# The gated rounds of a four-layer graph network: gate products by row with wide matmuls, and gates ahead of the closing network

## Chip, cores, metric

One core of one Trainium2 chip. The metric is the device time of one execution in microseconds (us), the median of several runs.

## What is computed

A stack of four graph layers over 6250 nodes and 100,000 edges that are sorted by target; each layer is followed by a residual sum and a layer norm. The change bears on the third one, a gated network of five rounds with a closing network of two layers; the second and fourth feed and follow it.

```python
# third layer, _L2_gnn_ref; S = 256, L = 5
h = jnp.pad(x, ((0, 0), (0, s - x.shape[-1])))
def step(h, Wl):
    m = h @ Wl
    agg = jax.ops.segment_sum(m[src], dst, num_segments=n)
    gi = agg @ w_ih.T + b_ih
    gh = h @ w_hh.T + b_hh
    ir, iz, in_ = jnp.split(gi, 3, axis=-1)
    hr, hz, hn = jnp.split(gh, 3, axis=-1)
    r = jax.nn.sigmoid(ir + hr)
    z = jax.nn.sigmoid(iz + hz)
    ng = jnp.tanh(in_ + r * hn)
    return ((1.0 - z) * ng + z * h, None)
h, _ = jax.lax.scan(step, h, W)
y = jax.nn.relu(jnp.concatenate([h, x], axis=-1) @ l0_w.T + l0_b)
y = jax.nn.relu(y @ l1_w.T + l1_b)
# then x = layernorm(x + y)
```

## The kernel before

**Tiles and chunks.** Nodes lie in 50 tiles of 125. Edges lie in 832 chunks of 128 slots (the last ones padding). Every gather layer, and every gated round, walks the same 832 chunks: GpSimd issues one indirect DMA for each chunk (`gather_rows`, L600), which brings 128 rows of a table in DRAM into one of 32 ring slots `rows`. A row of the state table has 256 floats. TensorE multiplies a chunk's rows by its one-hot matrix (`sum_half`, L648), VectorE adds the product to the sums `agg` of the chunk's tile (`add_half`, L671) and builds the one-hot matrices three halves ahead (`build_onehots`, L654). The unit is a half: 4 chunks, 8 halves in a turn of 32 chunks. ScalarE copies chunk indices from `rec` into `idx` (`stage_next`, L589) seven halves ahead, after it has seen `S.summed`, TensorE's counter of finished halves. So GpSimd can be at most 28 chunks ahead of TensorE.

**Gates.** 16 chunks (4 halves, numbered n = 0 to 3) make one place, and with each place goes the gate work of one tile, three places late (`LAG`). In a gated round (`layer2`) the state and the sums lie by column: 128 features on the partitions, nodes along the free dimension, so a product over 256 features takes two weights and each gate output takes two halves. Per tile TensorE does 24 matmuls of 125 columns (L1218): r and the state's share of n at n = 0, the sums' share of n and z at n = 1. ScalarE takes the sigmoids and tanh with the bias by partition (L1342 to L1355) and clears the sums (L1351). VectorE forms u at n = 0 and 1 (L1425, L1427, L1432) and the new state at n = 2 (L1438 to L1440). At n = 3 TensorE transposes the new state into rows (L1266), ScalarE copies them out (L1371), and SyncE stores them to the table of the next round (L1172). GpSimd waits for all stores (`stored`) before the next round, and fills the time with 34 scatters of late edge records (L624; 32 of them after the last round).

**Last round.** `last_body` has the closing network in addition: at n = 3 the first layer of tile p (`hid_ps`, L1321), and in the place after it, as the step "one back", the second layer (L1286, n = 0), residual and norm on VectorE (L1471 to L711 at n = 0, L721 and L722 at n = 1), a transpose (L1294, n = 2) and the projections for the last layer (L1299 to L1302, n = 3), which ScalarE copies out (L1402, L1405). Within each n the steps of the tile one back stand ahead of the gate steps.

Each engine runs its program in the order of the code, so a wait holds everything behind it. Each fp32 matmul is two instructions in the trace. The order of the steps of one tile, written by hand:

```python
for n in range(4):
    if turn.chunks():
        sum_half(pe, K, S, prod, turn, 4 * b + n, STATE, False)
    if n == 0 and back is not None:
        pe.wait_ge(hid_ok, turn.place_in_round(b, 1) + 1)
```

## Time and profile before

| | us |
|---|---|
| median of 3 runs | 10783.39 (10778.54 to 10784.75) |
| the profiled execution | 10784.13 |
| its span, first to last instruction | 10782.3 |
| busy: TensorE / VectorE / ScalarE / GpSimd | 6271.5 / 5463.8 / 2414.9 / 8042.6 |

GpSimd's busy share is 75% of the span and nearly flat over it. The five gated rounds take 4136 to 9677 us of the span: each has 832 gathers of some 1065 us and then its scatters. Busy time of TensorE is modelled for overlapping instructions: what one costs is read from the distance between starts, and the granted clock tells which of two levels (1.2 or 2.4 GHz) it had.

### The profile page before, as it was taken

To read this page: it belongs to the slowest core of one execution; us is meant where nothing else is said; L and a number is where in the kernel's file an instruction comes from. 1 tells how busy PE (TensorE), PEld (TensorE's weight loads), DVE (VectorE), ACT (ScalarE), POOL (GpSimd) and SP (SyncE) were. 2 spreads that over 40 slices of the span, in tenths; PEclk is the share of its full clock that TensorE was granted. 3 is DMA by queue.
4 is the path that set the end of the run, shared out by engine and by line. 5 is a ranking of instruction groups with operands and counts; after the bars stand their busy time and mean duration, and the time that the engine had idled before them with its cause. 6 is when DMAs were issued, how large, how long until landed. Compare 5 with 4: busy or idle time off the path is not lost. (4 is left out here: it accounts for less than half of the span.)

```text
span 10782.3 us, 166095 instructions
## 1 busy us (share of the span) xinstructions
PE 6271.5 (58%) x41988; PEld 5716.6 (53%) x41989; DVE 5463.8 (51%) x13530; ACT 2414.9 (22%) x7942; POOL 8042.6 (75%) x8248
## 2 busy tenths in 40 slices
PE   0000000455544445777677767776777688879998
PEld 0000000333333334777677767776777688878887
DVE  8886000444434443555455545554555456656665
ACT  0000000111123331111111111111111133336665
POOL 3777777777777777777777777777777777777776
PEclk9999999766655557889788879888989899989999
DMA  2000000222332224333433343334333433342223
GB/s 65 2 2 2 11 16 7 78 78 77 74 74 59 59 58 83 108 109 108 95 109 109 109 94 109 109 108 94 109 109 109 94 108 109 109 89 63 62 62 54
DMA packets 443219, 829.89 MB, mean 77 GB/s; under 512 B 179829, under 2 KB 260694, under 8 KB 442430
## 3 DMA queue, kind: packets, MB, share of 16 engines
q0 software_dynamic: 329728, 718.19, 27.2%
q1 hardware_dynamic: 113339, 109.86, 3.5%
q8 instruction: 72, 1.18, 0.0%
q14 instruction: 80, 0.66, 0.0%
HBM read 739.73 MB, written 87.77 MB: 77 GB/s over the span
## 5 line engine op out<-in xcount | busy, mean ns | idle before, releaser
L600 POOL DMA_INDIRECT rows<-state_table,idx x4160 | 4059.9, 976 | 1277.2 <-issue 1253.8
L671 DVE TENSOR_TENSOR agg<-agg,l_prod 128x250 f32 (+2 forms) x5824 | 2218.1, 381 | 3306.9 <-PE l_prod L648 1697.9
L648 PE MATMUL l_prod<-onehot,rows 128*128 128x125 f32 x16640 | 2557.2, 317 | 1218.7 <-DMA rows<-state_table,idx 603.7
L648 PEld LDWEIGHTS l_prod<-onehot,rows 128*128 128x128 f32 x16640 | 2376.6, 228 | 1362.2 <-DVE agg L671 1041.6
L645 PE MATMUL l_prod<-rows,onehot 128*125 128x130 f32 (+1 forms) x3328 | 759.6, 403 | 2124.9 <-DMA rows<-in_x_dram,idx 1573.7
L645 PEld LDWEIGHTS l_prod<-rows,onehot 128*125 128x125 f32 x3328 | 664.0, 296 | 2199.1 <-issue 1854.7
L298 POOL DMA_INDIRECT slots_table<-rec_stage,row_stage x784 | 824.7, 1052 | 382.4 <-issue 241.4
L654 DVE TENSOR_TENSOR onehot<-iota_row,rec 128x500 f32<-128x500 f32 x1465 | 986.7, 674 | 40.2 <-PEq L109 39.5
L1603 POOL DMA_INDIRECT l_gathered<-xcol_table,l_idx x832 | 798.8, 960 | 268.2 <-issue 233.8
L600 POOL DMA_INDIRECT rows<-rel_table,idx x832 | 791.9, 952 | 262.6 <-issue 250.8
L600 POOL DMA_INDIRECT rows<-in_x_dram,idx x832 | 797.5, 959 | 254.1 <-issue 246.5
L307 POOL DMA_INDIRECT slots_table<-rec_stage,row_stage x528 | 505.5, 957 | 168.0 <-issue 167.7
L1218 PE MATMUL l_rh<-state,w_hh_t 128*128 x4000 | 555.4, 284 | 0.0
L1218 PE MATMUL l_nz<-agg,w_comb 128*128 x4000 | 528.8, 275 | 0.0
L1218 PEld LDWEIGHTS l_rh<-state,w_hh_t 128*128 128x128 f32 x4000 | 520.1, 202 | 0.0
L1218 PEld LDWEIGHTS l_nz<-agg,w_comb 128*128 128x128 f32 x4000 | 487.5, 192 | 0.0
L589 ACT CAST idx<-rec 128x4 int32 (+1 forms) x1407 | 271.8, 194 | 944.6 <-PE l_prod L645 492.6
L907 DVE COPY rec<-rec 128x48 f32<-128x48 f32 x1 | 0.2, 217 | 899.3 <-PEq L109 899.3
L1342 ACT ACTIVATE l_gr<-l_rh,b_rz 128x125 f32<-128x125 f32 x250 | 91.6, 366 | 1289.2 <-PE l_rh L1218 1288.6
L1218 PE MATMUL l_rh<-agg,w_comb 128*128 x2000 | 357.2, 308 | 8.3 <-DVE agg L671 8.2
L1371 ACT COPY l_row<-l_trs 125x256 f32<-125x256 f32 x200 | 74.4, 372 | 1187.1 <-PE l_trs L1266 1187.1
L365 PE MATMUL count_ps<-hist,before 128*128 128x50 f32 x4 | 1.3, 434 | 575.2 <-DVEq L405 575.2
(271 smaller groups left out, 9466.4 us busy)
## 6 DMA issues: line engine op xcount, KB each, us to landing
rows<-state_table,idx POOLq DMA_INDIRECT x4160
rel_table<-l_relrow SPq DMA_DIRECT2D x50, 500.0 KB
state_table<-l_row SPq DMA_DIRECT2D x200, 125.0 KB
slots_table<-rec_stage,row_stage POOLq DMA_INDIRECT x1312
rows<-in_x_dram,idx POOLq DMA_INDIRECT x832
rows<-rel_table,idx POOLq DMA_INDIRECT x832
l_gathered<-xcol_table,l_idx POOLq DMA_INDIRECT x832
slots_table<-fill SPq DMA_DIRECT2D x8, 936.0 KB, 41.4
```

Of the source, the lines that this page charges most:

```text
L298: pool.indirect_dma_start(out=T["slots1"], out_offset=bass.IndirectOffsetOnAxis(ap=row_stage[:, r:r + 1], axis=0), in_=rec1_stage[:, r, :] ...
L307: pool.indirect_dma_start(out=T["slots2"], out_offset=bass.IndirectOffsetOnAxis(ap=row_stage[:, r:r + 1], axis=0), in_=rec2_stage[:, r, :] ...
L589: act.copy(K["idx"][:, q * STAGE:(q + 1) * STAGE], K["rec"][:, turn.column(more, STAGE), word])\
L600: pool.indirect_dma_start(out=K["rows"][:, r, 0:width], out_offset=None, in_=table, in_offset=bass.IndirectOffsetOnAxis(ap=K["idx"][:, r:r ...
L645: last = pe.matmul(p[0:LANES, 0:width], oh, K["rows"][:, r, 0:width], start=True, stop=True)
L648: last = pe.matmul(p[:, s * SLOT:s * SLOT + LANES], K["rows"][:, r, s * D:(s + 1) * D], oh, start=True, stop=True)
L654: dve.tensor_tensor(K["onehot"][:, q], K["iota_row"][:, None, 0:LANES].to_broadcast([128, HALF, LANES]), K["rec"][:, cols, 1:2].to_broadca ...
L671: dve.tensor_tensor(into, into, of, ALU.add).then_inc(S.added, 1)
L1218: last = pe.matmul(b[:, s, 0:LANES], weight[:, n % 2, out], of[n % 2], start=(n == 0), stop=(n == len(pairs) - 1))
L1342: act.activation(gr[:, 0, 0:LANES], r_b[:, 0, 0:LANES], ACT.Sigmoid, bias=K["b_rz"][:, 0:1])
L1371: act.copy(row[:, odd, :], trs[0:LANES, 0:STATE]).then_inc(row_ok, 1)
L1603: pool.indirect_dma_start(out=gathered[:, q, k * D:(k + 1) * D], out_offset=None, in_=T["xcol"], in_offset=bass.IndirectOffsetOnAxis(ap=id ...
```

## The change

- The state and the sums lie by row: 125 nodes on the partitions, 256 features along the free dimension. `sum_half` does one matmul of 256 columns for a chunk (it did two of 125).
- A tile's state and sums are turned into columns just before the products: two copies on ScalarE into `v_rows`, four transposes on TensorE (L1241 of the new file), one copy of 500 columns into `vt`. These are at n = 0.
- The products are wide and all at n = 1: five matmuls of 512 columns for r and z, the bias being the fifth with a row of ones, then twice three of 256 columns for n. All of VectorE's u is at n = 1 too, and waits for the last of the products. One sigmoid over 512 columns and one tanh over 256 replace two each.
- The new state comes out by row into `row` and is stored from there: no transposes and no copy ahead of the store.
- In the last round the gate steps stand ahead of the steps of the tile one back. The first layer of the closing network moves from n = 3 of its own place to n = 0 of the next one, with its inputs by three transposes at n = 3 (L1303 of the new file); the second layer moves to n = 1, the residual to n = 1, the norm to n = 2, its transpose to n = 3.
- The second layer drops a transpose and keeps its state by row; biases are loaded as rows of one partition; some buffers share memory (`xs` and `colrow` with the raw weight, `vt` with its transpose), so SyncE waits for `wt_ok` once ahead of the last round.

```diff
--- before.py
+++ after.py
...
-def sum_half(pe, K, S, prod, turn, h, width, by_row, scaled=None):
+def sum_half(pe, K, S, prod, turn, h, width, scaled=None):
...
-        if by_row:
-            last = pe.matmul(p[0:LANES, 0:width], oh, K["rows"][:, r, 0:width], start=True, stop=True)
-        else:
-            for s in range(2):
-                last = pe.matmul(p[:, s * SLOT:s * SLOT + LANES], K["rows"][:, r, s * D:(s + 1) * D], oh,
-                                 start=True, stop=True)
+        last = pe.matmul(p[0:LANES, 0:width], oh, K["rows"][:, r, 0:width], start=True, stop=True)
...
@@ layer1: PE, then ACT
-                        if n == 2 and turn.has(b):
...
-                            pe.transpose(tr[:, 0:LANES], x2[:, (b + 1) % 2, :], K["ident"][0:LANES, 0:LANES])\
-                                .then_inc(tr_ok, 1)
...
-                            act.wait_ge(tr_ok, turn.place(b) + 1)
-                            act.copy(state[:, bass.ds(now, LANES)], tr[:, 0:LANES]).then_inc(kept, 1)
+                            act.wait_ge(x2_ok, turn.place(b) + 1)
+                            act.copy(state[0:LANES, bass.ds(now, D)], x2[:, (b + 1) % 2, :]).then_inc(kept, 1)
...
@@ layer2, PE: gates
+            def product(out, at, width, pairs, bias):
+
+                for n, (v, weight) in enumerate(pairs):
+                    pe.matmul(out, vt[:, v, 0:LANES], weight[:, v % 2, at:at + width], start=(n == 0), stop=False)
+                return pe.matmul(out, K["ones"][0:1, 0:LANES], b_row[:, bias:bias + width], start=False, stop=True)
...
                 if n == 0:
...
-                    pe.wait_ge(S.added, turn.chunk(b * GROUP) + CREDIT)
-                    product(r_b, 0, [(w_comb, sums), (w_comb, sums), (w_hh, old), (w_hh, old)])
-                    product(h_b, 2, [(w_hh, old), (w_hh, old)]).then_inc(rh_ps, 1)
+                    pe.wait_ge(v_ok, place + 1)
+                    for k in range(4):
+                        last = pe.transpose(vt_ps[:, k, 0:LANES], v_rows[:, k * D:(k + 1) * D],
+                                            K["ident"][0:LANES, 0:LANES])
+                    last.then_inc(vt_ps_ok, 1)
                 if n == 1:
-                    product(n_b, 2, [(w_comb, sums), (w_comb, sums)])
-                    product(z_b, 1, [(w_comb, sums), (w_comb, sums), (w_hh, old), (w_hh, old)]).then_inc(nz_ps, 1)
+                    pe.wait_ge(vt_ok, place + 1)
+                    product(rz_ps[0:LANES, 0:RZ], 0, RZ, [(0, w_comb), (1, w_comb), (2, w_hh), (3, w_hh)], 0)\
+                        .then_inc(rz_ps_ok, 1)
+                    product(nn_ps[0:LANES, STATE:RZ], RZ, STATE, [(2, w_hh), (3, w_hh)], GATES)
+                    product(nn_ps[0:LANES, 0:STATE], RZ, STATE, [(0, w_comb), (1, w_comb)], RZ).then_inc(nn_ps_ok, 1)
...
@@ layer2, PE: last_body
+                        if now is not None:
+                            gates(turn, n, b, now, LAST)
                         if n == 0 and back is not None:
+                            pe.wait_ge(last_ok, turn.place_in_round(b, 1) + 1)
+                            if turn.has(b, 2):
+                                pe.wait_ge(proj_ok, turn.place_in_round(b, 1))
+                            for s in range(2):
+                                for k in range(3):
+                                    last = pe.matmul(hid_ps[:, s, 0:LANES], K["l0_t"][:, k, s * 128:(s + 1) * 128],
+                                                     last_t[:, k, 0:LANES], start=(k == 0), stop=(k == 2))
+                            last.then_inc(hid_ps_ok, 1)
+                        if n == 1 and back is not None:
                             pe.wait_ge(hid_ok, turn.place_in_round(b, 1) + 1)
...
-                        if n == 2 and back is not None:
+                        if n == 3 and back is not None:
                             pe.wait_ge(x3_ok, turn.place_in_round(b, 1) + 1)
...
+                        if n == 3 and now is not None:
...
+                            pe.wait_ge(new_ok, turn.place(b) + 1)
+                            for k, v in enumerate((row[:, odd, 0:D], row[:, odd, D:STATE], xs[:, odd, :])):
+                                last = pe.transpose(vt_ps[:, k, 0:LANES], v, K["ident"][0:LANES, 0:LANES])
+                            last.then_inc(last_ps_ok, 1)
...
@@ layer2, ACT: gate
                 if n == 0:
...
+                    act.copy(halved(v_rows[:, STATE:2 * STATE]), tile_rows(state, col))
+                    act.wait_ge(S.added, turn.chunk(b * GROUP) + CREDIT)
+                    act.sem_inc(passed, 1)
+                    act.copy(halved(v_rows[:, 0:STATE]), tile_rows(agg, col)).then_inc(v_ok, 1)
+                    act.wait_ge(vt_ps_ok, place + 1)
+                    act.copy(vt[:, :, 0:LANES], vt_ps[:, :, 0:LANES]).then_inc(vt_ok, 1)
...
@@ layer2, DVE: gate
-                    dve.wait_ge(r_ok, place + 1)
...
                 if n == 1:
...
+                    dve.wait_ge(rz_ok, place + 1)
+                    dve.wait_ge(nn_ps_ok, place + 1)
+                    dve.tensor_tensor(u[:], nn_ps[0:LANES, STATE:RZ], gates_rz[:, 0:STATE], ALU.mult)\
+                        .then_inc(u_step, 1)
...
@@ layer2, DVE: last_body
+                        if now is not None:
+                            gate(turn, n, b, now, True)
-                        if n == 0 and turn.has(b, 1):
+                        if n == 1 and turn.has(b, 1):
                             step = Steps(dve, y_step, turn.place_in_round(b, 1) * 2)
...
-                        if n == 1 and turn.has(b, 1):
+                        if n == 2 and turn.has(b, 1):
...
                             norm.scaled(dve, x3[:, 1 - odd, :], y[:], turn.place_in_round(b, 1)).then_inc(x3_ok, 1)
-                        if now is not None:
-                            gate(turn, n, b, now)
```

**TensorE in the last round, one tile.** Before, from the gate products at n = 0 (`l_rh` and `l_nz` are the banks of r, h and n, z; `l_trs` takes transposes and the second layer):

```order
L1218 MATMUL l_rh<-agg,w_comb 128x125 x2
L1218 MATMUL l_rh<-state,w_hh_t 128x125 x6
L648 MATMUL l_prod<-onehot,rows 128x125 x8
L1218 MATMUL l_nz<-agg,w_comb 128x125 x6
L1218 MATMUL l_nz<-state,w_hh_t 128x125 x2
L1218 MATMUL l_nz<-agg,w_comb 128x125 x2
L1218 MATMUL l_nz<-state,w_hh_t 128x125 x2
L1313 MATMUL l_trs<-ident,l_xs 128x125
L648 MATMUL l_prod<-onehot,rows 128x125 x8
L1294 MATMUL l_trs<-ident,l_x 128x125
L648 MATMUL l_prod<-onehot,rows 128x125 x8
L1299 MATMUL l_rest<-l_w_edge,l_x3t 125x128
```

Now, from n = 1 on (`l_rz_ps` and `l_nn_ps` are the banks of r, z and of n; `l_x` is the normed tile one back; `l_w_raw` holds the residual input):

```order
L1214 MATMUL l_rz_ps<-w_comb,l_vt 125x512 x2
L1214 MATMUL l_rz_ps<-w_hh_t,l_vt 125x512 x2
L1215 MATMUL l_rz_ps<-b_row,ones 125x512
L1214 MATMUL l_nn_ps<-w_hh_t,l_vt 125x256 x2
L1215 MATMUL l_nn_ps<-b_row,ones 125x256
L1214 MATMUL l_nn_ps<-w_comb,l_vt 125x256 x2
L1215 MATMUL l_nn_ps<-b_row,ones 125x256
L1290 MATMUL l_rest<-l_t,l_hid 125x128 x2
L644 MATMUL l_prod<-rows,onehot 125x256 x8
L1295 MATMUL l_rest<-ident,l_x 128x125
L1303 MATMUL l_trs<-ident,l_row 128x125 x2
L1303 MATMUL l_trs<-ident,l_w_raw 128x125
```

The products stand in one piece behind the half of n = 1, the second layer behind them, and the transposes of the tile one back and of this tile stand together behind the half of n = 3, where before only the normed tile's one stood, behind the half of n = 2.

**VectorE in the last round, one tile.** Before, from the end of the half of n = 0 to the end of that of n = 1 (`l_y` is the tile one back):

```order
L654 TENSOR_TENSOR onehot<-iota_row,rec 128x500
L1471 TENSOR_TENSOR l_y<-l_trs,l_b 125x128
L1472 SCALAR_TENSOR_TENSOR l_y<-l_y,l_xs 125x128
L709 BN_STATS l_stats<-l_y 125x6
L711 BN_AGGR l_mean_var<-l_stats 125x2
L1425 SCALAR_TENSOR_TENSOR l_u<-l_rh,b_n,l_gr 128x125
L1427 SCALAR_TENSOR_TENSOR l_u<-l_rh,b_n,l_gr 128x125
L539 TENSOR_LOAD chunk_col
...
L654 TENSOR_TENSOR onehot<-iota_row,rec 128x500
L721 RECIPROCAL l_rstd<-l_std 125x1
L722 TENSOR_SCALAR l_x<-l_y,l_mean_var,l_rstd 125x128
L1432 TENSOR_TENSOR l_u<-l_u,l_nz 128x2x125
```

Now, from u at n = 1 to the norm at n = 2 (the four adds of the half lie between):

```order
L1408 TENSOR_TENSOR l_u<-l_nn_ps,l_rz 125x256
L1411 TENSOR_TENSOR l_u<-l_u,l_nn_ps 125x256
L1451 TENSOR_TENSOR l_y<-l_rest,l_b 125x128
L1452 SCALAR_TENSOR_TENSOR l_y<-l_y,l_w_raw 125x128
L704 BN_STATS l_stats<-l_y 125x6
L706 BN_AGGR l_mean_var<-l_stats 125x2
...
L649 TENSOR_TENSOR onehot<-iota_row,rec 128x500
...
L1415 TENSOR_TENSOR l_dd<-state,l_u 125x256
L1416 TENSOR_TENSOR l_dd<-l_dd,l_rz 125x256
L1419 TENSOR_TENSOR l_row<-l_dd,l_u 125x256
L716 RECIPROCAL l_rstd<-l_std 125x1
L717 TENSOR_SCALAR l_x<-l_y,l_mean_var,l_rstd 125x128
```

The steps of the tile one back moved one half later, behind u, and the norm's last step (L717) stands behind the three steps of the new state.

## Rows read from the trace of the kernel before

**Rows 1.** Groups over the whole span: busy us, mean ns, then idle before and what ended it.

```profile
L600 POOL DMA_INDIRECT rows<-state_table,idx x4160 | 4059.9, 976 | 1277.2 <-issue 1253.8 <-ACT idx L589 13.1 <-ACT idx L580 10.3
...
L600 POOL DMA_INDIRECT rows<-rel_table,idx x832 | 791.9, 952 | 262.6 <-issue 250.8 <-ACT idx L580 9.4 <-ACT idx L589 2.4
```

**Rows 2.** Groups of GpSimd in the last gated round, 8570 to 9636 us.

```profile
L600 POOL DMA_INDIRECT rows<-state_table,idx x832 | 812.3, 976 | 253.5 <-issue 250.7 <-ACT idx L589 2.7
```

**Rows 3.** Timeline of GpSimd, third gated round: start us, us, instruction, idle before.

```profile
6807.60 0.95 POOL L600 DMA_INDIRECT rows<-state_table,idx  x1 [0.30 <-issue]
...
6811.35 1.25 POOL L600 DMA_INDIRECT rows<-state_table,idx  x1 [0.30 <-issue]
```

**Rows 4.** Timeline of VectorE, the same stretch.

```profile
6811.11 0.67 DVE L654 TENSOR_TENSOR onehot<-iota_row,rec 128x500 f32<-128x500 f32 x1
```

**Rows 5.** Timeline of TensorE, the same stretch.

```profile
6810.40 2.04 PE L648 MATMUL l_prod<-onehot,rows 128*128 128x125 f32 x16 [1.27 <-DMA rows<-state_table,idx]
```

**Rows 6.** Timeline of TensorE, last gated round, one tile.

```profile
9105.14 3.31 PE L648 MATMUL l_prod<-onehot,rows 128*128 128x125 f32 x16 [1.30 <-DMA rows<-state_table,idx]
...
9110.99 1.95 PE L648 MATMUL l_prod<-onehot,rows 128*128 128x125 f32 x16
9112.78 0.60 PE L1286 MATMUL l_trs<-l_t,l_hid 128*125 128x128 f32 x4
```

**Rows 7.** Timeline of VectorE, the same round.

```profile
9122.66 0.15 DVE L721 RECIPROCAL l_rstd<-l_std 125x1 f32<-125x1 f32 x1
9122.85 0.35 DVE L722 TENSOR_SCALAR l_x<-l_y,l_mean_var,l_rstd 125x128 f32<-125x128 f32 x1
...
9123.70 2.07 DVE L671 TENSOR_TENSOR agg<-agg,l_prod 128x250 f32 x4 [0.19 <-issue]
9125.69 0.67 DVE L654 TENSOR_TENSOR onehot<-iota_row,rec 128x500 f32<-128x500 f32 x1
...
9127.18 0.42 DVE L1440 TENSOR_TENSOR l_new<-l_dd,l_ng 128x250 f32<-128x250 f32 x1
...
9136.29 0.28 DVE L1471 TENSOR_TENSOR l_y<-l_trs,l_b 125x128 f32<-125x128 f32 x1
...
9137.38 0.18 DVE L711 BATCH_NORM_AGGREGATE l_mean_var<-l_stats 125x2 f32<-125x6 f32 x1 [0.15 <-DVE l_stats L709]
```

**Rows 8.** Stretches of that tile: us, busy by engine, granted clock (PEclk), DMA.

```profile
9102.40:9105.60 3.20, 0.90 (x7) 0.60 (x6) 2.62 (x8) 1.39 (x7) 2.59 (x3) 1.00 0.40 114
9105.80:9109.00 3.20, 3.20 (x16) 2.98 (x16) 2.22 (x6) 0.00 (x0) 2.41 (x3) 0.50 0.29 82
```

**Rows 9.** Timeline of TensorE as the second gated round begins (matmuls of 384 columns).

```profile
5253.16 1.45 PE L1233 MATMUL l_rest<-w_ih_t,l_w_t 128*128 128x384 f32 x4
5254.45 1.95 PE L648 MATMUL l_prod<-onehot,rows 128*128 128x125 f32 x16
```

**Rows 10.** Timeline of TensorE at the end of the last gated round.

```profile
9652.78 3.75 PE L648 MATMUL l_prod<-onehot,rows 128*128 128x125 f32 x16 [4.62 <-issue]
...
9681.63 0.47 PE L1294 MATMUL l_trs<-ident,l_x 125*128 125x125 f32 x1 [2.36 <-DVE l_x L722]
9682.62 0.79 PE L1299 MATMUL l_rest<-l_w_edge,l_x3t 128*125 128x128 f32 x2 [0.52 <-ACT state L1389]
```

**Rows 11.** Timeline of GpSimd at the end of the last gated round.

```profile
9634.85 0.94 POOL L600 DMA_INDIRECT rows<-state_table,idx  x1 [0.30 <-issue]
...
9691.65 0.97 POOL L1603 DMA_INDIRECT l_gathered<-xcol_table,l_idx  x1 [14.64 <-ACT l_idx L1686]
```

**Rows 12.** Timeline of ScalarE, the last copy of that round.

```profile
9685.12 0.27 ACT L1405 COPY l_colrow<-l_rest 125x128 f32<-125x128 f32 x1
```

**Rows 13.** Timeline of SyncE's queue at the end of the first gated round.

```profile
5227.65 14.61 SPq L1172 DMA_DIRECT2D state_table<-l_row  x2
```

**Rows 14.** Timeline of GpSimd, the same end.

```profile
5245.72 0.98 POOL L600 DMA_INDIRECT rows<-state_table,idx  x1 [0.30 <-issue]
```

185 lines of the change are left out of this document (70 added, 115 removed).

## The prediction

> **What bounds the kernel now.** I read the groups first. GpSimd issues 4160 gathers of the state table, 976 ns each with 0.3 us between them, and what ended its idle time is "issue", its own next instruction, in all but 23 of 1277 us [rows 1]. So nobody delays the gathers: a gated round lasts as long as GpSimd takes for them. In the last round that is (812.3 + 253.5) / 832 = 1.281 us a chunk, and a place of 16 chunks takes 20.5 us [rows 2]. All gate work hides below that pace while its loop of one tile closes within 20.5 us, or while the delay it builds up stays below the lead of GpSimd: seven halves, 28 chunks, 28 x 1.281 = 36 us. The lead that counts is smaller, since ScalarE stages indices between its gate steps; I put it at 24 us, the half of n = 2 being staged some 10 us late behind the tanh.
>
> Then the ends of the rounds. After the first gated round the last store of a tile is issued at 5227.65 + 14.61 = 5242.3 us [rows 13], and the next round's first gather is at 5245.72 without a wait [rows 14]. The last round is different: its last half starts on TensorE at 9652.78 [rows 10], though its last gather was issued at 9634.85 [rows 11]. That is 17.9 us, where the middle of a round shows 6810.40 - 6807.60 = 2.8 us [rows 3, 5]; so TensorE already ends 15 us behind. The last projection is copied at 9685.12 + 0.27 [rows 12], and GpSimd stands idle for 14.64 us until 9691.65 [rows 11]. This chain, not the scatters, sets the end there.
>
> **Part 1, the sums.** A half is 16 instructions and takes 9112.78 - 9110.99 = 1.79 us, 0.112 us each [rows 6]. Afterwards it is 8 instructions of 256 columns. Four of 384 columns take 5254.45 - 5253.16 = 1.29 us, 0.84 ns a column [rows 9]; 256 columns are 0.215 and 512 are 0.43 us. A half becomes 1.72 us. Gain 0.07 us, all of it under cover of GpSimd: nothing.
>
> **Part 2, the products.** Before 48 instructions x 0.112 = 5.4 us a tile, cut in two. Now 10 x 0.43 + 12 x 0.215 = 6.9 us in one piece, plus four transposes at 0.11 each. In rounds 1 to 4 the chain behind the products is: u 0.9 us, four adds 2.0, one-hot and new state 1.9, the next adds 2.0. It closes before the next place comes, and TensorE has some 14.4 of 20.5 us of work. Cost: nothing, covered by GpSimd's pace.
>
> **Part 3, the last round.** Here the same engine order becomes a loop. I start it at the half of n = 1, t = 0. TensorE: half 1.7, products 6.9, so t = 8.6. VectorE waits for the last product (0.3 us of latency, an estimate from the transpose of 0.47 us [rows 10], of which some 0.2 is its turn in the queue), makes u in two steps of 0.42 like L1440 [rows 7], 0.9 us, and the steps of the tile one back in 9137.38 + 0.18 - 9136.29 = 1.27 [rows 7]: t = 11.1. Then the adds of the half of n = 2, with 0.2 for the loads of their columns and 9125.69 - 9123.70 = 2.0 [rows 7]; from the start of the one-hot to the end of the new state 9127.18 + 0.42 - 9125.69 = 1.9 [rows 7]; the norm 9122.85 + 0.35 - 9122.66 = 0.54 [rows 7]: t = 15.75. TensorE has done its other two halves by t = 12.6 and stands for 3.2 us at the transpose of the tile one back. From that transpose to the projection is 9682.62 - 9681.63 = 0.99 us at the end of the round [rows 10], 0.85 at the upper clock. Then projection 6 x 0.112, half 1.72, transposes 0.45, first layer 12 x 0.112: 5.05 us. The loop closes at t = 20.8. Nothing in it can be overlapped with the next turn of the same loop, and 20.8 is already above 20.5.
>
> Now the clock. Before, TensorE waits around 9103 to 9105 us, busy for 0.90 of 3.20 us, and in the stretch after it the granted clock is 0.50, the lower level, with TensorE fully busy [rows 8]; the half there takes 3.31 instead of 1.95 us [rows 6]. That costs 1.4 us once per tile, and now lies in slack. In the changed loop the wait is 3.2 us and wholly empty, and what follows it (5.05 us) is all on the loop. I take one such slow stretch a tile, 1.4 to 1.7 us with the longer work behind it, and get 22.4 to 22.5 us. The bounds are none (20.8) and two (24).
>
> The Trainium skill, "TensorE: Matmul & The Clock Gate", section "HAM oscillation — how this bites in real kernels", describes just this, a wait in each tile after which each tile's work starts cold, and says that work which runs long enough between waits stays warm. By the first half of that the sum is as above, by the second it would be that of the full clock.
>
> Sum of part 3: 47 tiles have both steps. 47 x (22.5 - 20.5) = 94 us; 15 us of it are the lag that TensorE has at the end already; the tail behind the last half grows, since the last tile's first layer now waits for its transposes, a copy and the projection of the tile before, and the products are longer: about 6 us. Together +85.
>
> **Part 4, ends of rounds 1 to 4.** Copies to `v_rows`, transposes and `vt` add 2.3 us ahead of the last tile's products, these add 1.5, and one pair of transposes and one copy behind the new state (1.9) go. These three figures are estimates from like steps (0.112 us a transpose, 0.3 to 0.6 a copy). The last store comes some 1.5 to 2 us later. Between its issue and the next gather lie 5245.72 - 5242.26 = 3.5 us in the first round, of which landing takes 2 to 3 (a gather lands in 2.8 with its issue [rows 3, 5]); so 1 us is in hand. Cost +1.5.
>
> **Part 5, the gathers themselves.** A gather takes 976 ns here but 952 in layer 2 [rows 1]: 0.024 x 832 = 20 us a round. The reason is to be seen at 6811.35, where one takes 1.25 instead of 0.95 us [rows 3]: VectorE started a one-hot, 0.67 us with both inputs in SBUF, at 6811.11 [rows 4]. The gather's issue waits until it ends. The Trainium skill, "SBUF — State Buffer", section "Who interferes with whom", says that a VectorE instruction with two SBUF inputs contends with a GpSimd instruction that reads SBUF; The trace agrees. By that rule alone the term would be zero, since the kinds of instruction stay the same. What decides is the distance of the two starts, and the change shifts it at the halves behind the products. Bounds over rounds 1 to 4: all 80 us gone, or twice as much, +80. At the full clock the half of n = 1 would come just free, the others mixed; I take -10.
>
> **Sum.** +85 + 1.5 - 10 = +76 on the profiled execution's own 10784.1 us: 10860. The median of the runs shown, 10783.4, is 0.7 below it, so 10860 stands for the median as well. No change can be told from this measurement within 0.2%, 22 us.
>
> **Rivals.**
> - *The clock stays up.* If the wait of 3.2 us brings no slow stretch, the loop is 20.8: 47 x 0.3 = 14, eaten by the 15 us of lag; +6, +1.5 and -10 leave about 10782, no change. For it: TensorE is busy for more than 80% of the loop. Against: a shorter wait brings one before [rows 8]. Chance 0.22.
> - *Faster: the one-hots miss the gathers.* Most of the 20 us a round go in rounds 1 to 4 (-70) and in the last one too, which then must not be bound by TensorE: -90 to -70, about 10700. It decides at a shift of 0.3 us in VectorE's start against GpSimd's. For it: layer 2, with matmuls by row, shows 952 [rows 1]. Against: there no products displace the halves. Chance 0.12.
> - *Slower still.* Two slow stretches a tile, or products that run partly slow: loop 24 us, 47 x 3.5 - 15 + 7.5 - 10 = +147, 10931. For it: between the transposes, copies and projection TensorE stands again and again. Chance 0.12.
> - *The change does nothing.* GpSimd's lead covers all: if TensorE works ahead of what I take (the first layer overlapping the wait), only ends and gathers move, 10775 to 10795. Chance 0.06.
>
> **Numbers.** The forecast has 0.48, its own range 10825 to 10905. The range reaches from 10765 to 10930 and leaves out the faster case and half of the one beyond. Slower by over 0.2%: 0.48 + 0.12 + 0.06 of the full-clock case = 0.66. Within: 0.22. Faster: 0.12.
>
> **What would show it.** GpSimd waits for `idx` (ScalarE L580 and L589) in the last round, tens of us, and the last round's 832 gathers take over 1100 us where they take 1065. TensorE's starts of one tile lie 22 to 23 us apart there, and 20.5 in rounds 1 to 4. TensorE waits at the transpose of `l_x` for VectorE, 2 to 3 us a tile, with a granted clock of 0.50 after it. Rounds 1 to 4 keep their length within 15 us each. The forecast is wrong if the last round has no wait for `idx` at all; the fifth part is wrong if the mean of a gather leaves 0.96 to 0.99 us.

## The result

| | us |
|---|---|
| before | 10785.9 (10778.5 to 10790.5, 8 runs) |
| after | 11051.9 (11042.3 to 11058.5, 8 runs) |
| ratio | 1.0247 (95% interval 1.0235 to 1.0258) |

2.5% slower: +266 us, where +76 was forecast. The side was right, the size lies far above the range.

### The profile page after: what moved, and what is told of

Its sections match the earlier page's. It is cut to its first block and busy times, and to the rows that moved or that the text cites. A ratio compares the mean times of both kernels' runs of the same rounds, so it can differ in the third digit from the quotient of the medians.

```text
span 11049.3 us, 136299 instructions
## 1 busy us (share of the span) xinstructions
PE 6794.9 (61%) x27818; PEld 4730.8 (43%) x27819; DVE 5446.3 (49%) x13280; ACT 2472.9 (22%) x7490; POOL 8091.5 (73%) x8248
## 5 line engine op out<-in xcount | busy, mean ns | idle before, releaser
L600 POOL DMA_INDIRECT rows<-state_table,idx x4160 | 4107.0, 987 | 1472.6 <-issue 1215.6
L644 PE MATMUL l_prod<-rows,onehot 128*125 128x256 f32 (+2 forms) x11648 | 3103.5, 427 | 2541.4 <-DMA rows<-in_x_dram,idx 1562.8
L644 PEld LDWEIGHTS l_prod<-rows,onehot 128*125 128x125 f32 x11648 | 2412.2, 241 | 3092.1 <-issue 2218.2
L666 DVE TENSOR_TENSOR agg<-agg,l_prod 125x256 f32 (+2 forms) x5824 | 2235.2, 384 | 2626.3 <-PE l_prod L644 1780.1
L1241 PE MATMUL l_trs<-ident,l_rz 125*128 125x125 f32 x1000 | 226.7, 369 | 591.8 <-ACT l_rz L1333 591.8
L1214 PE MATMUL l_rz_ps<-w_comb,l_vt 128*125 128x512 f32 x1000 | 517.8, 643 | 2.7 <-ACT l_vt L1335 2.7
L1214 PE MATMUL l_rz_ps<-w_hh_t,l_vt 128*125 128x512 f32 x1000 | 471.7, 594 | 0.0
L1241 PEld LDWEIGHTS l_trs<-ident,l_rz 125*128 125x128 f32 x1000 | 154.3, 188 | 680.8 <-ACT l_rz L1333 671.1
L1215 PE MATMUL l_nn_ps<-b_row,ones 1*125 1x256 f32 x1000 | 345.7, 425 | 0.0
L1040 ACT ACTIVATE rows<-rows,rec 128x128 f32<-128x128 f32 x832 | 265.6, 389 | 249.5 <-DMA rows<-rel_table,idx 249.3
L624 POOL DMA_INDIRECT slots_table<-late_rec,late_row x256 | 253.7, 991 | 78.0 <-issue 78.0
```

The costliest lines, as they stand in the source:

```text
L600: pool.indirect_dma_start(out=K["rows"][:, r, 0:width], out_offset=None, in_=table, in_offset=bass.IndirectOffsetOnAxis(ap=K["idx"][:, r:r ...
L644: last = pe.matmul(p[0:LANES, 0:width], oh, K["rows"][:, r, 0:width], start=True, stop=True)
L666: dve.tensor_tensor(into, into, of, ALU.add).then_inc(S.added, 1)
L1040: last = act.activation(K["rows"][:, r, 0:D], K["rows"][:, r, 0:D], ACT.Copy, scale=K["rec"][:, turn.column(r, 1), 3])
L1214: pe.matmul(out, vt[:, v, 0:LANES], weight[:, v % 2, at:at + width], start=(n == 0), stop=False)
L1215: return pe.matmul(out, K["ones"][0:1, 0:LANES], b_row[:, bias:bias + width], start=False, stop=True)
```

## The profile after

The page's groups of the gathers (columns as in [rows 1]):

```profile
L600 POOL DMA_INDIRECT rows<-state_table,idx x4160 | 4107.0, 987 | 1472.6 <-issue 1215.6
...
L600 POOL DMA_INDIRECT rows<-rel_table,idx x832 | 787.4, 946 | 262.6 <-issue 249.9
```

Against [rows 1] GpSimd stands idle for 1472.6 us between its gathers in place of 1277.2, and "issue" explains no more of it than before. Here is who ended the rest, in the groups of GpSimd in the last gated round, 8654 to 9881 us:

```profile
L600 POOL DMA_INDIRECT rows<-state_table,idx x832 | 816.0, 981 | 416.5 <-issue 232.3 <-ACT idx L589 184.2
```

Where [rows 2] had 2.7 us of waiting for indices, there are now 184.2. Each such figure includes the 0.3 us that stands before every gather; the idle time of the round grew by 416.5 - 253.5 = 163 us. The waits come one by one, one for each place of 16 chunks (timeline of GpSimd):

```profile
9811.09 0.95 POOL L600 DMA_INDIRECT rows<-state_table,idx  x1 [0.30 <-issue]
9815.75 0.94 POOL L600 DMA_INDIRECT rows<-state_table,idx  x1 [3.71 <-ACT idx L589]
...
9835.14 0.94 POOL L600 DMA_INDIRECT rows<-state_table,idx  x1 [0.30 <-issue]
9839.77 0.94 POOL L600 DMA_INDIRECT rows<-state_table,idx  x1 [3.70 <-ACT idx L589]
```

9839.77 - 9815.75 = 24.02 us: GpSimd runs at the pace of somebody's loop. The loop is TensorE's (its timeline in the same round, one tile; it answers to [rows 6]):

```profile
9411.00 1.89 PE L644 MATMUL l_prod<-rows,onehot 128*125 128x256 f32 x8
9412.73 1.88 PE L1214 MATMUL l_rz_ps<-w_comb,l_vt 128*125 128x512 f32 x4
9414.45 1.88 PE L1214 MATMUL l_rz_ps<-w_hh_t,l_vt 128*125 128x512 f32 x4
9416.26 1.12 PE L1215 MATMUL l_rz_ps<-b_row,ones 1*125 1x512 f32 x2
9417.31 1.13 PE L1214 MATMUL l_nn_ps<-w_hh_t,l_vt 128*125 128x256 f32 x4
9418.36 0.69 PE L1215 MATMUL l_nn_ps<-b_row,ones 1*125 1x256 f32 x2
...
9420.67 0.70 PE L1290 MATMUL l_rest<-l_t,l_hid 128*125 128x128 f32 x4
9421.20 3.62 PE L644 MATMUL l_prod<-rows,onehot 128*125 128x256 f32 x16
9427.91 0.33 PE L1295 MATMUL l_rest<-ident,l_x 125*128 125x125 f32 x1 [3.09 <-DVE l_x L717]
...
9430.25 3.18 PE L644 MATMUL l_prod<-rows,onehot 128*125 128x256 f32 x8
9433.26 0.59 PE L1241 MATMUL l_trs<-ident,l_rz 125*128 125x125 f32 x4
9433.69 1.50 PE L1284 MATMUL l_rest<-l_last_t,l_t 128*128 128x125 f32 x12
9435.03 1.25 PE L644 MATMUL l_prod<-rows,onehot 128*125 128x256 f32 x5
```

From half to half 9435.03 - 9411.00 = 24.03 us. Three of five tiles take this long, the others 25.7 and 25.1 us: over the 40 tiles in the middle of the round the mean of the loop is 24.6 us. (Loops are given below as such means, from the starts of the same product or transpose in one tile and the next.) The gate products reach from 9412.73 to 9420.67, 7.94 us. Then TensorE waits 3.09 us for the norm, and the half behind that wait takes 9433.26 - 9430.25 = 3.01 us where the one at 9411.00 took 1.73. The stretches of the wait and behind it, with the granted clock (columns as in [rows 8]):

```profile
9424.90:9428.00 3.10, 0.09 (x1) 0.09 (x1) 2.72 (x8) 0.00 (x0) 2.49 (x3) 1.00 0.33 92
9428.00:9431.50 3.50, 3.38 (x13) 2.51 (x14) 2.27 (x5) 1.43 (x6) 2.59 (x4) 0.70 0.32 95
```

That much was in the prediction. This was not: rounds 1 to 4 have a loop too (TensorE, fourth gated round):

```profile
7950.00 1.99 PE L644 MATMUL l_prod<-rows,onehot 128*125 128x256 f32 x8 [0.63 <-DVE agg L666]
7954.95 1.10 PE L1241 MATMUL l_trs<-ident,l_rz 125*128 125x125 f32 x4 [2.96 <-ACT l_rz L1333]
7955.84 3.11 PE L644 MATMUL l_prod<-rows,onehot 128*125 128x256 f32 x8
7958.78 1.88 PE L1214 MATMUL l_rz_ps<-w_comb,l_vt 128*125 128x512 f32 x4
...
7976.05 1.09 PE L1241 MATMUL l_trs<-ident,l_rz 125*128 125x125 f32 x4 [2.98 <-ACT l_rz L1333]
7976.93 2.34 PE L644 MATMUL l_prod<-rows,onehot 128*125 128x256 f32 x5
```

7976.93 - 7955.84 = 21.09 us against GpSimd's 20.5; the mean over the four rounds is 21.2. TensorE stands 2.96 us at the transposes of `v_rows`, which wait for ScalarE's copy of the sums (L1333), which waits for VectorE's adds of the half of n = 3 (L666). The half behind it takes 2.94 us. The wait's own chain, on VectorE and ScalarE (two timelines):

```profile
7971.53 0.42 DVE L1415 TENSOR_TENSOR l_dd<-state,l_u 125x256 f32<-125x256 f32 x1
...
7973.32 2.08 DVE L666 TENSOR_TENSOR agg<-agg,l_prod 125x256 f32 x4 [0.33 <-PE l_prod L644]
```

```profile
7975.59 0.40 ACT L1333 COPY l_rz<-agg 125x256 f32 x1 [1.20 <-DVE agg L666]
```

**Where the 266 us are.** The first to last gather of each gated round, the gap before the next round's first gather, and the gap before layer four's first one, from the timelines of GpSimd:

| | before | after | difference |
|---|---|---|---|
| last round, its 832 gathers | 1065.4 | 1226.5 | +161 |
| gap before layer four ([rows 11] before) | 14.65 | 37.51 | +23 |
| rounds 1 to 4, their gathers | 4260.2 | 4314.5 | +54 |
| rounds 1 to 4, wait for the stores at their end | 4 x 0.30 | 7.0, 6.8, 8.4, 6.0 | +27 |
| scatters, other layers | | | about +2 |

The last row is what is left. Of the 54 us in rounds 1 to 4, 43 are gathers that take longer and 11 are waits for indices. Layer four's first gather in the changed kernel:

```profile
9960.27 0.97 POOL L1581 DMA_INDIRECT l_gathered<-xcol_table,l_idx  x1 [37.51 <-ACT l_idx L1664]
```

## The experiments

Each ratio is to the kernel before on the same chip. That kernel took 10785.9 us beside the change, 10790.1 beside experiments 1 to 4, 10802.5 beside 5 to 8 and 10795.6 beside 9 to 11, so a distance from the change is taken between the ratios, times 10786. "Last round" is the time from the first to the last of its 832 gathers (before 1065, after 1226), "gap" the one before layer four.

### 1. Without the bias products

The result lacks the biases of the gates.

```diff
-                    pe.matmul(out, vt[:, v, 0:LANES], weight[:, v % 2, at:at + width], start=(n == 0), stop=False)
-                return pe.matmul(out, K["ones"][0:1, 0:LANES], b_row[:, bias:bias + width], start=False, stop=True)
+                    last = pe.matmul(out, vt[:, v, 0:LANES], weight[:, v % 2, at:at + width], start=(n == 0),
+                                     stop=(n == len(pairs) - 1))
+                return last
```

> The changed kernel without the three bias matmuls of a tile (biases of the gates are left out of the result). In its trace these take 1.05 + 0.63 + 0.63 = 2.3 us of TensorE a tile. Theory (a loop of one tile through TensorE bounds the last round, and one of 21.1 us nearly so the four before): the last round's loop falls from 24.05 to some 21.7 us and the round by 47 x 2.3 = 110 us; in rounds 1 to 4 the loop falls below 20.5 us, TensorE's lag does not grow to 25 us, and the waits at the ends of rounds (7 us each) go: together -140 to -160 us against the changed kernel. Rival (TensorE's lag comes from the order of the closing steps alone, or from the gathers): under -30 us, since 2.3 us would be hidden in TensorE's waits.

10872.1 us, ratio 1.0073 (1.0057 to 1.009): some 188 us less than the change, more than expected. Last round 1116, which is the 110 us expected there, gap 29.8, ends of rounds 1 to 4 back at 0.3 us. The mean loop of the last round falls from 24.6 to 22.2 us, that of rounds 1 to 4 from 21.2 to 20.6, which is GpSimd's pace.

The products of a tile take 7.94 us with the biases and 5.16 without, so the biases cost 2.78 us and not the 2.3 of their own three rows. The rest lies beside them. Here is a product of 256 columns without a bias (timeline of TensorE in this run); its four instructions take 0.86 us, where the changed kernel took 1.05:

```profile
9402.47 1.03 PE L1214 MATMUL l_nn_ps<-w_hh_t,l_vt 128*125 128x256 f32 x4
9403.33 1.03 PE L1214 MATMUL l_nn_ps<-w_comb,l_vt 128*125 128x256 f32 x4
9404.19 0.60 PE L1291 MATMUL l_rest<-l_t,l_hid 128*125 128x128 f32 x4
```

And here are the weight loads of the changed kernel around its first bias (PEld is the load of the stationary operand). The last load of 128 rows starts at 9415.31, together with the matmul before its own. The load for the bias, whose operands have one row, starts only with its own matmul, 0.76 us after the load before it ended:

```profile
9415.31 0.19 PEld L1214 LDWEIGHTS l_rz_ps<-w_hh_t,l_vt 128*125 128x125 f32 x1 [0.24 <-issue]
9416.25 0.29 PEld L1215 LDWEIGHTS l_rz_ps<-b_row,ones 1*125 1x125 f32 x2 [0.76 <-issue]
9417.30 0.72 PEld L1214 LDWEIGHTS l_nn_ps<-w_hh_t,l_vt 128*125 128x125 f32 x4 [0.76 <-issue]
```

### 2. By row, but with the closing steps ahead of the gate steps as before

The first layer stays at n = 3 of its own place, second layer n = 0, norm n = 1, its transpose n = 2, projections n = 3:

```diff
-                        if now is not None:
-                            gates(turn, n, b, now, LAST)
                         if n == 0 and back is not None:
-                            pe.wait_ge(last_ok, turn.place_in_round(b, 1) + 1)
...
-                        if n == 3 and back is not None:
+                        if n == 2 and back is not None:
                             pe.wait_ge(x3_ok, turn.place_in_round(b, 1) + 1)
...
+                        if now is not None:
+                            gates(turn, n, b, now, LAST)
                         if n == 3 and now is not None:
```

> The changed kernel with the second half of the change undone: rows and wide matmuls stay, but in the last round the steps of the tile one back stand ahead of the gate steps, and the first layer stands in its own place at n = 3 as before. Theory (the order makes the loop): new state -> transposes -> copy -> first layer -> half -> second layer closes in about 22.4 us in place of 24.05, so -70 to -90 us against the changed kernel and rounds 1 to 4 unchanged. Rival (the wide products make the loop, and the order does not matter): within 20 us of the changed kernel. Rival (all of it is the order): the last round back to 1065 us, -180.

10933.6, ratio 1.0134 (1.0117 to 1.015): some 122 us less, more than the 70 to 90 expected. Last round 1108, its mean loop 21.8 us, gap 32.3. Rounds 1 to 4 as in the change. So the order is part of it, and the products by row alone cost 10933.6 - 10790.1 = 144 us.

### 3 and 4. Useless matmuls in the waits

Twelve products of 128 columns, 2.8 us, into a bank whose content is dead, just ahead of the wait: 3 in the last round alone, 4 in all five.

```diff
+                        if n == 3 and back is not None and now is not None:
+                            pe.wait_ge(u_ok, turn.place(b) + 1)
+                            fill(12)
                         if n == 3 and back is not None:
                             pe.wait_ge(x3_ok, turn.place_in_round(b, 1) + 1)
```

```diff
+                    if not isinstance(rnd, int) and turn.has(b, 1):
+                        pe.wait_ge(u_ok, place)
+                        fill(12)
                     pe.wait_ge(v_ok, place + 1)
```

> The changed kernel with 12 useless matmuls (128 columns, 24 instructions, 2.7 us) on TensorE in the last round where it waits some 3.1 us for the normed tile one back. Clock theory (the wait brings the lower clock on the 5 us behind it, 2.1 us a tile): the granted clock stays 1.0 there, the loop falls from 24.05 to 22 us, -90 to -100 us. Rival (the clock is not on the loop, or the wait is not idle for it): 0, or slower if the 2.7 us do not fit the wait.

10971.6, ratio 1.0166 (1.0149 to 1.0183): some 87 less, just under what was expected. Timeline of TensorE, one tile of the last round:

```profile
9401.10 1.89 PE L644 MATMUL l_prod<-rows,onehot 128*125 128x256 f32 x8
...
9411.31 3.62 PE L644 MATMUL l_prod<-rows,onehot 128*125 128x256 f32 x16
9414.76 2.84 PE L1220 MATMUL l_nn_ps<-ident 128*128 128x128 f32 x24
9418.04 0.33 PE L1303 MATMUL l_rest<-ident,l_x 125*128 125x125 f32 x1 [0.44 <-DVE l_x L717]
...
9418.88 0.48 PE L1316 MATMUL l_rest<-l_w_edge,l_x3t 128*125 128x128 f32 x2
...
9420.02 1.89 PE L644 MATMUL l_prod<-rows,onehot 128*125 128x256 f32 x8
...
9423.86 0.38 PE L644 MATMUL l_prod<-rows,onehot 128*125 128x256 f32 x1
```

The granted clock is 1.00 over 9000 to 9600 us, where the change has 0.91 there. Work that does nothing shortens the loop to 9423.86 - 9401.10 = 22.76 us here and 22.9 in the mean, and the last round to 1153. That is the loop at the upper clock.

> The same, and 12 such matmuls in rounds 1 to 4 too, ahead of the wait for the rows of sums at n = 0, where TensorE stands 3.0 us. Clock theory: the half of n = 1 behind it takes 1.7 in place of 2.9 us, the loop of rounds 1 to 4 falls from 21.1 to 19.9 us, below GpSimd's 20.6, the lag stays at 3 us and the ends of rounds lose their 7 us of wait: -30 to -45 us more than e3. Rival (the lag is not the cause of the waits at the ends): 0 against e3.

10901.8, ratio 1.0105 (1.0088 to 1.0122): 70 less again, more than I had expected. The waits at the ends of rounds 1 to 4 are gone (0.3 us each), their gathers take 1068 to 1070 us. Group of GpSimd, fourth gated round:

```profile
L600 POOL DMA_INDIRECT rows<-state_table,idx x832 | 816.2, 981 | 253.5 <-issue 251.0 <-ACT idx L589 2.4
```

So with the products as long as they are, the slow half behind the wait is what lifts the loop of rounds 1 to 4 above the pace; experiment 1 shows that shorter products bring it below the pace as well, with the slow stretches still there (granted clock 0.87 in those rounds).

### 5. Both: no bias products, waits filled

> The changed kernel without its three bias matmuls of a tile (the biases of r, z and n are left out of the result) and with the twelve useless matmuls ahead of the waits of all five rounds. If bias matmuls, clock and the loop of the last round are the whole loss, the loop of the last round is 23.0 - 2.3 = 20.7 us at the upper clock, close to the 20.5 us of GpSimd's pace: last round 1070 to 1085 us, ends of the rounds without waits, 10800 us in all (10790 to 10825). Rival: the loss has another part that neither touches (the longer gathers, a chain over ScalarE): above 10840.

10797.7, ratio 0.9995 (0.9986 to 1.0005). Last round 1055, below what I expected, gap 16.5, rounds 1 to 4 1069 to 1073, no waits at their ends. The length of the products and the clock, with the loops that they close, are the whole loss, to within some 20 us: rounds 1 to 4 are still 22 us longer than in the trace of the kernel before, by gathers of 0.980 to 0.985 us, and the last round is 11 us shorter, with gathers of 0.963. That these nearly cancel is chance.

### 6. The state's share of the products one place earlier

All work and all results kept. The old state of the next tile is copied at n = 1, transposed at n = 2, and multiplied at n = 3, into the same banks; only the sums' share stays at n = 1.

```diff
+            def ahead(turn, n, b, rnd):
...
+                if n == 3:
...
+                    pe.wait_ge(ht_ok, turn.place(b, -1) + 1)
+                    product(rz_ps[0:LANES, 0:RZ], 0, RZ, [(2, w_hh), (3, w_hh)], 0, stop=False)
+                    product(nn_ps[0:LANES, STATE:RZ], RZ, STATE, [(2, w_hh), (3, w_hh)], GATES)
...
-                    product(rz_ps[0:LANES, 0:RZ], 0, RZ, [(0, w_comb), (1, w_comb), (2, w_hh), (3, w_hh)], 0)\
+                    product(rz_ps[0:LANES, 0:RZ], 0, RZ, [(0, w_comb), (1, w_comb)], None, start=False)\
                         .then_inc(rz_ps_ok, 1)
-                    product(nn_ps[0:LANES, STATE:RZ], RZ, STATE, [(2, w_hh), (3, w_hh)], GATES)
```

> The changed kernel with the state's share of the gate products (two products of 512 columns, two of 256, two biases, 4.5 us) moved to n = 3 of the place before, where TensorE stands idle for 3 us; nothing is left out. If the length of the products on the loop and the idle wait (with the clock) are the cause, the loop drops below 20.5 us, TensorE's clock stays up, the last round takes 1070 to 1085 us, and the kernel 10820 us (10795 to 10850). Rival: the work is only shifted to another place of the same loop (the wait ends on VectorE's norm, and the work ahead of it now makes that late): loop 23 us, 10950 or more.

10813.4, ratio 1.0011 (1.0002 to 1.0021), against 1.0247 for the change, and within what was expected. Last round 1067, its mean loop 20.6 us, gap 17.1. Timeline of TensorE, last round, from the state's share to the sums' share:

```profile
9400.01 1.88 PE L1216 MATMUL l_rz_ps<-w_hh_t,l_vt 128*125 128x512 f32 x4
...
9403.93 0.69 PE L1219 MATMUL l_nn_ps<-b_row,ones 1*125 1x256 f32 x2
9404.55 0.33 PE L1317 MATMUL l_rest<-ident,l_x 125*128 125x125 f32 x1
...
9412.14 1.88 PE L1216 MATMUL l_rz_ps<-w_comb,l_vt 128*125 128x512 f32 x4
```

There is no wait at the transpose of `l_x` any more: the 4.5 us of products stand where TensorE used to wait.

### 7. The order alone

The kernel before, by column, with the closing steps moved as the change moves them.

```diff
+                        if now is not None:
+                            gates(turn, n, b, now, LAST)
                         if n == 0 and back is not None:
...
+                            for s in range(2):
+                                for k in range(3):
+                                    v = xt[:, 0:LANES] if k == 2 else new[:, k, 0:LANES]
...
-                        if n == 2 and back is not None:
...
+                        if n == 3 and back is not None:
                             pe.wait_ge(x3_ok, turn.place_in_round(b, 1) + 1)
```

> The kernel before, by column as it was, with only the order of the last round changed: gate steps ahead of the steps of the tile one back, the first layer one place later, second layer at n = 1, norm at n = 2, its transpose and projections at n = 3. Theory (the long row products make the new order a loop, the order alone is nearly harmless): products stand 2.7 us at n = 0 and 2.7 us at n = 1, so the loop from n = 1 is 24 - 5 = 19 us, below the pace; last round 1065 to 1075, gap behind it 20 to 30 us for the later first layer; 10800 us (10790 to 10815). Rival, the order alone costs: the by-row kernel with the old order was 118 us faster than the change, so the order's share is about that here too: 10880 to 10910.

10861.5, ratio 1.0056 (1.0039 to 1.0073): +59, between the two expectations and outside both. Last round 1120, gap 28.2. TensorE, one tile:

```profile
9410.50 0.33 PE L1310 MATMUL l_rest<-ident,l_x 125*128 125x125 f32 x1 [3.18 <-DVE l_x L722]
...
9412.55 3.52 PE L648 MATMUL l_prod<-onehot,rows 128*128 128x125 f32 x16
...
9431.82 0.33 PE L1310 MATMUL l_rest<-ident,l_x 125*128 125x125 f32 x1 [3.14 <-DVE l_x L722]
```

The order alone closes the loop, with the same wait and the same slow half. The tile shown takes 21.3 us, the others up to 22.9, the mean is 22.2. My theory of 19 us left out the clock, the projections and the steps between. By ratio the two halves of the change cost 1.3% and 0.6% alone, and 2.5% together. The mean loops of the last round fit that: 21.8 and 22.2 us alone, 24.6 together, against a pace of 20.5. That the lead of GpSimd hides a part only once adds to it; how much of it is not parted here.

### 8. One-hots in four pieces with a scalar operand, on the kernel before

```diff
-    dve.tensor_tensor(K["onehot"][:, q], K["iota_row"][:, None, 0:LANES].to_broadcast([128, HALF, LANES]),
-                      K["rec"][:, cols, 1:2].to_broadcast([128, HALF, LANES]), ALU.is_equal).then_inc(S.onehot, 1)
+    for k in range(HALF):
+        last = dve.tensor_scalar(K["onehot"][:, q, k, :], K["iota_row"][:, 0:LANES], column_of(K, cols, k), None,
+                                 ALU.is_equal)
+    last.then_inc(S.onehot, 1)
```

> The kernel before with each one-hot block of 500 columns built by four instructions of 125 columns, each with one tensor from SBUF (the iota) and the slot number as a scalar by partition, in place of one instruction with two tensors from SBUF. Theory (a gather whose start falls into an instruction of VectorE with two tensors in SBUF waits for its end): the mean gather of the gated rounds falls from 0.976 to about 0.95 us, some 20 us a gated round and 15 us in the first two layers: 10670 us (10650 to 10700). Rival (any work of VectorE at the start of a gather prolongs it, or the instruction's speed mode does): mean gather stays at 0.97 to 0.98, 10780 to 10800; four short instructions could also hit more starts, 10800 to 10850.

10699.4, ratio 0.9907 (0.9891 to 0.9924). Faster than both kernels. The page's group against [rows 1]:

```profile
L600 POOL DMA_INDIRECT rows<-state_table,idx x4160 | 3973.9, 955 | 1278.2 <-issue 1253.6
```

The two profiled executions differ by 88 us (spans of 10782.3 and 10694.6), and 4059.9 - 3973.9 = 86 of these lie in these gathers; the medians on one chip differ by 103. Four pieces cost VectorE more than one piece, 0.86 us instead of 0.67, and nobody waits for that here.

### 9. Four pieces that keep two tensors from SBUF

The edit, against the kernel of experiment 8:

```diff
-        last = dve.tensor_scalar(K["onehot"][:, q, k, :], K["iota_row"][:, 0:LANES], column_of(K, cols, k), None,
-                                 ALU.is_equal)
+        last = dve.tensor_tensor(K["onehot"][:, q, k, :], K["iota_row"][:, 0:LANES],
+                                 column_of(K, cols, k).to_broadcast([128, LANES]), ALU.is_equal)
```

> The kernel before with each one-hot block built by four instructions of 125 columns that still have two tensors from SBUF. It parts the two readings of e9. If the second tensor is what makes a gather wait, some gathers still wait, though only for a short piece each or for one after the other: mean gather 0.965 to 0.98, 10740 to 10800. If only the length of one instruction counts, it falls to 0.955 as in e9: 10700.

10711.3, ratio 0.992 (0.9904 to 0.9937).

```profile
L600 POOL DMA_INDIRECT rows<-state_table,idx x4160 | 3989.3, 959 | 1277.9 <-issue 1256.0
```

My theory's figure is missed, the rival's nearly met. Most of the gain is the length of one instruction; 3989.3 - 3973.9 = 15 of the 86 us go with the second tensor. The two ratios alone would not show that difference, as their intervals overlap.

### 10 and 11. The same one-hots on the repaired and on the changed kernel

> The by-row kernel with the state's share ahead (e7) and one-hots by four instructions with a scalar by partition (as e9). Theory: what is left of its loss against the kernel before is longer gathers, 0.981 us, and these come from the one-hots; the mean falls to 0.955 to 0.96 as it did by column, and with no loop above the pace it takes 10813 - 5 x 20 = 10710 us (10690 to 10730), level with the by-column kernel with the same one-hots (10699). Rival: GpSimd becomes so fast (20.15 us a place) that TensorE, busy nearly the whole place, is the bound: waits for idx come back, 10750 or more.

10695.1, ratio 0.9909 (0.9892 to 0.9925): the kernel of experiment 6 with these one-hots is level with experiment 8.

> The changed kernel with nothing but those one-hots. Theory (TensorE's loop, 21.15 us a tile in rounds 1 to 4 and 24.05 in the last, is the bound, not GpSimd): shorter gathers only turn into longer waits for idx. The first two layers gain some 5 to 8 us, rounds 1 to 4 at most 5 us each (each place ends up at 21.1 us x 52 less the lead of GpSimd), the last round nothing: 11030 us (11005 to 11050). Rival: the gathers still set rounds 1 to 4, so that these gain 20 us each: 10960.

11167.3, ratio 1.0345 (1.0328 to 1.0362): **1% slower than the change** (1.0345 - 1.0247, some 106 us), which neither theory had. The same edit that gains 103 us on the kernel before loses here. Groups of GpSimd in the last round:

```profile
L600 POOL DMA_INDIRECT rows<-state_table,idx x832 | 794.6, 955 | 479.5 <-issue 258.2 <-ACT idx L589 221.3
```

The gathers did become short, 955 ns, but the waits grew from 184.2 to 221.3 us, and the idle time of the round from 416.5 to 479.5. The last round is 35 us longer than in the change, and rounds 1 to 4 with the gaps behind them are 79 us longer: the one-hots stand on VectorE ahead of the new state and the norm, for which TensorE waits. The mean loops went from 21.2 to 21.6 us in rounds 1 to 4 and from 24.6 to 25.3 in the last, and the granted clock over 9000 to 9600 us from 0.91 to 0.87. One one-hot accounts for 0.19 us of a loop; I ascribe the rest to the other half on the loop and to more slow stretches, which no run here parts.

## Why the prediction was wrong

**Part 1** (half 1.79 to 1.72 us, worth nothing) was right: 1.73 at the upper clock.

**Part 2 failed twice.** The size: 6.9 us was forecast for the products, 7.94 measured. The price of a column was right: 512 columns with 128 rows took 1.72 / 4 = 0.43 us, and 256 columns 0.216, in the halves of this kernel as in the products of experiment 1. What the sum left out is the change between operands of 128 rows and of one. There the weight load doesn't start ahead (experiment 1), and each instruction beside such a change, and between the two instructions of a bias, takes some 0.1 us more: 0.52 to 0.53 us for 512 columns in place of 0.43, 0.30 to 0.32 for 256 in place of 0.216. Eleven such instructions in a tile make up the 1.06 us that were missing. With them and their own columns the biases cost 2.78 us a tile (experiment 1), over a third of the products.

The conclusion: "It closes before the next place comes ... Cost: nothing". The chain listed there ends with "the next adds". Behind them the change itself puts ScalarE's copy of the sums and TensorE's transposes, and the half and the products behind these: it is a loop, 21.2 us in the mean. With 14.4 us of work in 20.5 I also let the clock out of account, though I had it in part 3. TensorE idles there for 2.96 us, and pays with a slow half. Experiment 4 shows this to be worth 70 us; experiment 1 shows that shorter products bring the loop below the pace without that. With products of 6.9 us it would have closed at 21.2 - 1.06, about 20.1 us (an estimate from these two figures), so that the chain would have been no cost had the size been right.

**Part 3 had the mechanism right and its loop too short.** Wait of 3.2 us at the transpose of `l_x`: 3.09 measured. Clock: one slow stretch a tile, 22.5 - 20.8 = 1.7 us over 47 tiles, 80 us. The last round has 52 stretches at the lower level, 267 us in all, and experiment 3, which takes nearly all of them away, shortens the mean loop by 24.6 - 22.9 = 1.7 us and the round by 73.5. The loop at the upper clock: 20.8 forecast, 22.76 in the tile shown of experiment 3. The difference of 2 us is the products (+1.0), and the stretch from the transpose to the next half of n = 1, 9423.86 - 9418.04 = 5.8 us where 5.05 were forecast, mostly the projection: 9420.02 - 9418.88 = 1.14 instead of 6 x 0.112 = 0.67 us. Five of its six instructions take some 0.2 us, with a bias of one row in the middle of them. Since 20.5 is the pace, almost the whole error goes to the result: (24.6 - 20.5) x 47 = 193 us, where the forecast had 94. The last round grew by only 161: GpSimd's lead took up some 30 us, twice the 15 in the sum (its first long wait comes at the 197th gather of the round). With these 15, 94 - 15 = 79 were forecast. The gap before layer four grew by 23 instead of 6.

The Trainium skill, "TensorE: Matmul & The Clock Gate", section "HAM oscillation — how this bites in real kernels", says that a wait in each tile makes each tile's work start cold. The runs agree with it in both kinds of round: the granted clock is 0.70 behind the wait for `l_x`, and 0.59 in the half behind the wait for `v_rows` (7955.8 to 7958.8 us). Useless work in these waits is worth 87 and 70 us (experiments 3 and 4).

**Part 4** forecast +1.5 us for the ends of rounds 1 to 4; they cost 27. The last store is not late by the steps that were added behind the last half, but because TensorE starts its last half 25 to 27 us behind GpSimd's last gather of the round, where it was 18 to 22. It is the loop of part 2 again.

**Part 5** forecast -10 us for the gathers of rounds 1 to 4. They grew longer: 0.984 to 0.993 us a gather, some +43 us; two of the four means leave the bounds that were set. The direction was a guess about phases and was wrong. The mechanism was right but for its end: the gather at 6811.35 had 0.43 us of the one-hot still before it [rows 3, 4] and took 0.30 us more, and so it is with the others (last section).

**What would show it.** Waits for `idx`, a last round over 1100 us, the wait at `l_x` and the lower clock behind it all came. "20.5 in rounds 1 to 4" did not, and neither did starts 22 to 23 us apart in the last. The rival with the 24 us loop was the nearest, 10931, and still 121 us short; it had two slow stretches, where it was one stretch, a longer loop, and a second loop in rounds 1 to 4.

## What to carry to other kernels

When a kernel is bound by one engine's steady pace, look for every loop that a change closes between the other engines, in each kind of round, and follow it until it comes back to its own first instruction. A chain listed to "the next adds" is not yet shown to be open. Within such a loop everything counts in full, also the time around a bias product with one row and a slow half behind a wait; outside it, the same things are free.

Where a loop has a wait, look for work that needs nothing of the loop and put it there: moving the state's share gave back 2.4 of the 2.5% without removing anything. And an edit must be judged on the engine that is the bound: the same one-hots gain 103 us where GpSimd is, and lose some 106 where it is not.

## What the runs showed of the hardware

- **A gather that starts while VectorE runs an instruction with two tensors in SBUF is prolonged by what is left of it, less 0.13 us.** Taking for each of the 4160 gathers of the state table the VectorE instruction that runs at its start: in the kernel before, 526 of 648 that start within a one-hot (0.67 us) are longer than the median of 0.946 us by over 20 ns, 113 us in all. Of 1220 that start within an add whose second input is in PSUM, none is. Of 1949 that start with VectorE idle, 5 are. In the changed kernel the one-hots make 149 us. The 0.13 us are the median, over the delayed gathers, of what is left less the lengthening; nine in ten lie between 0.126 and 0.135 us, in both kernels and in experiments 8 and 9. Nor does the very start count: in the kernel before none of the 20 that start in the first 0.04 us of a one-hot is delayed, and each later one is, up to the last 0.13 us. So that much of every short instruction is free: four short one-hots cost 33 us with two tensors and 15 us with a scalar (the same count in experiments 9 and 8). With one tensor in SBUF and a scalar, 278 of 714 are still delayed, by the same length, but only from some 0.06 to 0.09 us behind the start of a piece on; why these too, is open.
- **Between operands of 128 rows and of one row a matmul takes some 0.1 us more.** Start to start at the upper clock, medians of the changed kernel: 512 columns 0.429 us between matmuls of 128 rows, 0.517 to 0.531 where it or the next one has one row; 256 columns 0.216 and 0.304 to 0.318, the latter also for the first of 128 rows behind a one-row matmul. The weight load of a matmul of 128 rows starts together with the matmul before its own, that of a one-row bias only with its own. A change from one row to another one-row matmul costs the same. Why the load waits was not tried.
- **Useless work can pay.** Twelve matmuls in a wait of 3.09 us raised the granted clock from 0.91 to 1.00 (9000 to 9600 us) and made the kernel some 87 us faster.
